# An adaLN, state-space and FFN block on eight cores: inputs modulated on ScalarE, turned drives kept in SBUF, the gate's Silu moved

### Which function is being tuned?

```python
mod = (silu(c) @ wmod).reshape(B, 6, 1, -1)           # sa, ca, ga, sb, cb, gb
h = layernorm(x) * (1 + ca) + sa                      # x: (2, 2048, 128) f32
xi, z = split(h @ W_in.T)                             # 256 + 256 channels
u = silu(depthwise_causal_conv4(xi) + conv_b)
Bmat, Cmat = split(u @ W_x.T)                         # 16 states each
dt = softplus(u @ W_dt.T + b_dt);  A = -exp(A_log)
s_t = exp(dt_t * A) * s_(t-1) + dt_t * B_t * u_t      # scan over 2048 tokens, 256 channels x 16 states
y = (sum_n s_t * C_t + D * u) * silu(z)
x = x + ga' * (y @ W_out.T)                           # ga', gb': sign(g) * max(|g|, 0.25)
h = layernorm(x) * (1 + cb) + sb
x = x + gb' * (gelu(h @ binarized(w1).T + b1) @ binarized(w2).T + b2)
```

### What does the change do?

The modulated inputs of chunks 1 and 2, and the three halo columns behind each, are made by ACT instead of DVE, ahead of the second half's softplus. ACT copies each bank of turned drives to one of two SBUF places (the spent input rows of chunk 2 and the spent `u` of chunk 1), and the DVE step reads it there; PE turns the next drives as soon as the copy is made, 4 steps ahead of their use. The second half of z goes to `bank_c`, after the sums of the second half have been turned; both matmuls of z no longer wait for each other's Silu, and ACT's Silu stage of the gate stands before own decay 10 instead of 3. The name of the change also speaks of the convolution of chunk 1; the diff has no line on it, and the kernel before has it on PE.

```diff
--- before.py
+++ after.py
...
@@ -146,6 +146,7 @@
         head_x = [own_d[:, NSTATE + 4 * (k + 1):NSTATE + 4 * (k + 2), :] for k in range(2)]
         head_o = sz[:, 0, :]
         da_places = [own_d[:, NSTATE + 12 + k, :] for k in range(RING)]
+        d_places = (x_late[:, 0, :], u_odd[:, 0, :])
         part = sb("part", [P, TILES])
         span = sb("span", [P, TILES])
         old = sb("old", [P, TILES])
...
@@ -189,7 +190,7 @@
         x1t_banks = (bank_c, da_ps[:, DA_BANKS - 1, :])
         x1_banks = (bank_b[:, 0:OUT_PART * DM], bank_b[:, OUT_PART * DM:])
         out_banks = (bank_y[:, 0:OUT_PART * DM], bank_a[:, 0:OUT_PART * DM])
-        z_bank = bank_b
+        z_banks = (bank_b, bank_c)
         bc_banks = (da_banks[0][:, 0:P], bank_a[:, 0:P], bank_c[:, 0:P], da_banks[1][:, 0:P])
         bt_banks = (head_sums[:, 0:P], bank_a[:, P:2 * P], bank_c[:, 0:P])
         dt_banks = ((bank_y, bank_c), (bank_b, bank_a), (bank_y, bank_c), (da_banks[0], da_banks[1]))
...
@@ -415,6 +416,18 @@
                 act.wait_ge(S["x_mm"], HALF)
                 act.activation(u[0][:, 0, :], x_banks[0][0], ACT.Silu, bias=convb_c[:, 0:1]).then_inc(S["silu_x"], 1)
 
+            def front_h(c):
+
+                act.wait_ge(S["xt_done"], c + 1)
+                act.activation(h_t[:, c, HALO:HALO + CH], xt_banks[c], ACT.Identity, scale=mod_c[:, CA:CA + 1],
+                               bias=mod_c[:, SA:SA + 1]).then_inc(S["h_ready"], 1)
+
+            def halo_behind(c):
+
+                act.wait_ge(S["keep_r"], 1)
+                act.activation(h_t[:, c + 1, 0:HALO], xt_banks[c][:, CH - HALO:CH], ACT.Identity,
+                               scale=mod_keep[:, 0, c:c + 1], bias=mod_keep[:, 1, c:c + 1]).then_inc(S["halo_done"], 1)
+
             def soft_exp(c, half):
 
                 act.wait_ge(S["dt_mm"], made(c, half))
...
@@ -480,6 +493,15 @@
                 act.activation(own_decay_place(i), dt_own[:, half, :], ACT.Exp, scale=a_c[:, i:i + 1]
                                ).then_inc(S["own_da"], 1)
 
+            def keep_d(k):
+
+                act.wait_ge(S["d_load"], k + 1)
+                if k == 1:
+                    act.wait_ge(S["dtu_done"], made(1, 1))
+                if k >= 2:
+                    act.wait_ge(S["x_done"], (k - 1) * LOAD_STEPS)
+                act.activation(d_places[k % 2], bank_y, ACT.Copy).then_inc(S["d_kept"], 1)
+
             def copy_sums(half):
 
                 act.wait_ge(S["o_sums"], HALF_GROUPS * (half + 1))
...
@@ -504,7 +526,7 @@
                 act.preload_act_table_set(SILU_TABLE)
                 for half in range(HALF):
                     act.wait_ge(S["z_mm"], half + 1)
-                    act.activation(sz[:, half, :], z_bank, ACT.Silu).then_inc(S["silu_z"], 1)
+                    act.activation(sz[:, half, :], z_banks[half], ACT.Silu).then_inc(S["silu_z"], 1)
                 act.preload_act_table_set(EXP_LN_TABLE)
 
             def prior_span():
...
@@ -522,6 +544,8 @@
 
             def beside_steps(q):
 
+                if q == 0:
+                    keep_d(0)
                 if q == PRE_STEPS:
                     silu_stage((1, OWN))
                 if q == PRE_STEPS + 1:
...
@@ -536,6 +560,8 @@
                     soft(1, 1)
                 if q == PRE_STEPS + 6:
                     prior_span()
+                if q % LOAD_STEPS == LOAD_STEPS - 2 and q < STEPS - LOAD_STEPS:
+                    keep_d(q // LOAD_STEPS + 1)
                 if q == HALF_STEPS + 4:
                     copy_sums(0)
 
...
@@ -547,7 +573,7 @@
                     act.activation(w2_abs, w2[:], ACT.Abs).then_inc(S["w_abs"], 1)
                 if i == 4:
                     copy_sums(1)
-                if i == 3:
+                if i == 10:
                     silu_gate()
                 if i == 8:
                     act.wait_ge(S["g_sign"], 1)
...
@@ -579,6 +605,9 @@
             act.activation(a_c, a_c, ACT.Exp).then_inc(S["a_exp"], 1)
             soft(0, 0)
             bc_copy_first()
+            for c in (1, 2):
+                front_h(c)
+                halo_behind(c)
             soft(0, 1)
             head_copy_b()
 
...
@@ -669,12 +698,6 @@
                 dve.tensor_scalar(h_t[:, 1, 0:HALO], h_t[:, 0, CH:CH + HALO], keep_c[:, 0:1], None,
                                   ALU.mult).then_inc(S["halo_done"], 1)
 
-            def halo_behind(c):
-
-                dve.wait_ge(S["keep_r"], 1)
-                dve.tensor_scalar(h_t[:, c + 1, 0:HALO], xt_banks[c][:, CH - HALO:CH], mod_keep[:, 0, c:c + 1],
-                                  mod_keep[:, 1, c:c + 1], ALU.mult, ALU.add).then_inc(S["halo_done"], 1)
-
             def front_dt(c, half):
 
                 dve.wait_ge(S["sp_ln"], made(c, half))
...
@@ -752,13 +775,13 @@
             def step(q):
 
                 half, c, blk, pr = step_parts(q)
-                dve.wait_ge(S["d_load"], q // LOAD_STEPS + 1)
+                dve.wait_ge(S["d_kept"], q // LOAD_STEPS + 1)
                 dve.wait_ge(S["e_done"], q + 1)
                 g = q // HALF
                 if g >= 2:
                     dve.wait_ge(S["o_sums"], g - 1)
                 pair = slice(blk * P + pr * 2 * STRIP, blk * P + (pr + 1) * 2 * STRIP)
-                d = bank_y[:, pair].rearrange("p (j d) -> p j d", j=2)
+                d = d_places[q // LOAD_STEPS % 2][:, pair].rearrange("p (j d) -> p j d", j=2)
                 dve.tensor_tensor(x_places[g % 2][:, 2 * pr:2 * pr + 2, :].rearrange("p j (n d) -> p j n d", n=NSTATE),
                                   e_places[q % E_RING].rearrange("p j (n d) -> p j n d", n=NSTATE),
                                   d.unsqueeze(2).to_broadcast([P, 2, NSTATE, STRIP]), ALU.mult).then_inc(S["x_done"], 1)
...
@@ -939,14 +962,11 @@
             last.then_inc(S["keep_r"], 1)
             dve.wait_ge(S["a_exp"], 1)
             dve.tensor_scalar(a_c, a_c, -1.0, None, ALU.mult).then_inc(S["a_ready"], 1)
+            first_halo()
             dve.wait_ge(S["silu_x"], HALF)
             front_dt(0, 0)
             suffix_sums(0, 0)
             front_dtu(0, 0)
-            first_halo()
-            for c in (1, 2):
-                front_h(c)
-                halo_behind(c)
 
             for q in range(HEAD_STEPS):
                 beside_head(q)
...
@@ -1030,8 +1050,8 @@
                 if half == 0:
                     pe.wait_ge(S["e_done"], STEPS)
                 else:
-                    pe.wait_ge(S["silu_z"], 1)
-                pe.matmul(z_bank, win[:, DI + half * P:DI + (half + 1) * P], h_t[:, OWN, HALO:HALO + CH],
+                    pe.wait_ge(S["carry_done"], HALF)
+                pe.matmul(z_banks[half], win[:, DI + half * P:DI + (half + 1) * P], h_t[:, OWN, HALO:HALO + CH],
                           start=True, stop=True).then_inc(S["z_mm"], 1)
 
             def dt_bias(c, half):
...
@@ -1143,7 +1163,8 @@
                     pe.wait_ge(S["suffix_part"], 1)
                     pe.wait_ge(S["dtu_done"], made(2, 0))
                 else:
-                    pe.wait_ge(S["x_done"], k * LOAD_STEPS)
+                    pe.wait_ge(S["d_kept"], k)
+                    pe.wait_ge(S["dtu_done"], made(c, half))
                 for t in range(TT):
                     last = pe.transpose(bank_y[:, t * P:(t + 1) * P], dtu[c][:, half, t * P:(t + 1) * P], ident[:])
                 last.then_inc(S["d_load"], 1)
...
@@ -1324,17 +1345,17 @@
             sum_group(1)
             proj_dt(1, 1)
             step_group(3)
+            load_d(1)
             for g in range(TT, len(GROUPS)):
                 step_group(g)
                 sum_group(g - 2)
                 if g - 2 == HALF_GROUPS - 1:
                     turn_sums(0)
-                if HALF * g % LOAD_STEPS == 0:
-                    load_d(HALF * g // LOAD_STEPS)
+                if HALF * g % LOAD_STEPS == LOAD_STEPS // 2 and HALF * g < STEPS - LOAD_STEPS:
+                    load_d(HALF * g // LOAD_STEPS + 1)
             sum_group(len(GROUPS) - 2)
             in_z(0)
             sum_group(len(GROUPS) - 1)
-            in_z(1)
             turn_sums(1)
 
             def gate_products():
...
@@ -1368,6 +1389,10 @@
             for i in range(TILES):
                 if i == 8:
                     alpha_sums()
+                if i == 3:
+                    in_z(1)
+                if i == NSTATE:
+                    pe.wait_ge(S["silu_z"], HALF)
                 y_sum(i)
                 if i == NSTATE + 5:
                     pe.wait_ge(S["silu_z"], HALF)
```

More of the change, by code:

```diff
@@ L210, in adaln_mamba_ffn @@
             "head_copied", "head_turned", "head_part", "suffix_done", "span_done", "old_done",
-            "rows_r", "diag_a_r", "bt_mm", "bt_done", "step_mm", "e_done", "x_done", "d_load", "o_sums", "o_copied",
+            "rows_r", "diag_a_r", "bt_mm", "bt_done", "step_mm", "e_done", "x_done", "d_load", "d_kept", "o_sums", "o_copied",
```

### What did one profiled run look like?

How to read it: one execution, slowest core, us unless ns; L and a number is a source line. 1 busy time by engine, 2 the same in 40 slices (tenths; PEclk the granted TensorE clock), 3 DMA queues, 4 the chain that set the end, 5 groups by cost and what they waited for, 6 DMA issues and landing times.

```text
span 185.1 us, 2367 instructions; the slowest of 8 cores (182.8 to 185.1 us)
## 1 busy us (share of the span) xinstructions
PE 168.3 (91%) x761; PEld 69.7 (38%) x761; DVE 143.4 (77%) x233; ACT 112.6 (61%) x154; POOL 112.6 (61%) x113
## 2 busy tenths in 40 slices
PE   7899969999999999996998698873999999998994
PEld 2333334232444443321222123113546333544693
DVE  2579798555699997789898788995799999993700
ACT  2504452449878996757596696979965455530480
POOL 3135992999900000099999999635698799970000
PEclk9979996999999999998799999997599999999999
DMA  4691039991000000899999300000000000000001
GB/s 80 200 294 30 7 63 215 255 321 66 0 4 2 0 0 14 174 262 294 271 326 346 149 0 0 0 0 4 0 0 0 2 2 0 0 0 0 4 0 57
DMA packets 8832, 15.91 MB, mean 86 GB/s; under 512 B 1298, under 2 KB 5363, under 8 KB 8820
## 3 DMA queue, kind: packets, MB, share of 16 engines
q1 hardware_dynamic: 8820, 15.76, 30.6%
HBM read 15.37 MB, written 0.39 MB: 85 GB/s over the span
## 4 chain that ended last, share of the span: by engine, by line
PE 69%; ACT 10%; DVE 9%; POOL 5%; issue 3%; DMA 2%; DVEq 0%; ACTq 0%; POOLq 0%
PE stage_ps L1216 11%; PE ab_ps L1019 7%; PE da_ps L1172 6%; PE stage_ps L1019 5%; PE stage_ps L1193 4%; PE da_ps L1019 4%; PE stage_ps L1065 3%; PE ab_ps L1172 3%; POOL xn L398 3%; ACT xn L468 2%; PE da_ps L1127 2%; DVE front_b L762 2%; PE ab_ps L1065 2%; PE da_ps L1065 2%; DMA front_a<-in_x 2%
## 5 line engine op out<-in xcount | busy, mean ns | idle before, releaser
L387 POOL TENSOR_TENSOR own_d<-dtu,own_d 128x512 f32<-128x512 f32 x32 | 39.6, 1300 | 27.8 <-DMA own_d<-bc_scratch 27.8
L480 ACT ACTIVATE da_ps<-log_odd,cols 128x512 f32<-128x512 f32 x32 | 21.8, 692 | 12.9 <-DVE front_b L791 4.8
L468 ACT ACTIVATE xn<-da_ps 128x1024 f32<-128x1024 f32 x22 | 22.0, 1021 | 4.4 <-PE da_ps L1172 2.2
L1172 PE MATMUL da_ps<-diag_a,dt_pair 32*128 32x512 f32 x96 | 22.5, 658 | 1.2 <-ACT h_all L468 1.2
L378 POOL TENSOR_TENSOR own_d<-dtu,brep 128x512 f32<-128x512 f32 x16 | 19.7, 1281 | 3.3 <-DMA brep<-bc_scratch 3.3
L398 POOL TENSOR_TENSOR xn<-xn,brep 128x512 f32<-128x512 f32 x10 | 12.5, 1267 | 8.3 <-DVE xn L791 8.3
L742 DVE CUSTOM_DVE_ANT_0 own_d<-own_d 128x512 f32<-128x512 f32 x16 | 13.4, 886 | 3.1 <-ACT own_d L442 3.1
L762 DVE TENSOR_TENSOR front_a<-xn,stage_ps 128x1024 f32<-128x1024 f32 x11 | 13.2, 1215 | 1.9 <-PE stage_ps L1148 1.5
L726 DVE TENSOR_TENSOR own_d<-own_d,da_ps 128x1024 f32<-128x1024 f32 x8 | 9.4, 1218 | 5.9 <-ACT own_d L456 5.1
L791 DVE TENSOR_TENSOR_SCAN xn<-da_ps,carry,own_d 128x512 f32<-128x512 f32 x10 | 12.2, 1266 | 2.1 <-ACT da_ps L480 2.0
L762 DVE TENSOR_TENSOR front_b<-xn,stage_ps 128x1024 f32<-128x1024 f32 x11 | 13.1, 1215 | 0.0
(11 more groups left out here) (239 smaller groups left out, 346.5 us busy)
## 6 DMA issues: line engine op xcount, KB each, us to landing
brep<-bc_scratch SPq DMA_DIRECT2D x16, 512.0 KB, 15.5
own_d<-bc_scratch SPq DMA_DIRECT2D x8, 512.0 KB, 12.0
front_a<-in_x SPq DMA_DIRECT2D x2, 256.0 KB, 4.4
x_late<-in_x SPq DMA_DIRECT2D x2, 256.0 KB, 6.1
w<-in_w_t SPq DMA_DIRECT2D x2, 256.0 KB
win<-in_win_t SPq DMA_DIRECT2D x1, 256.0 KB, 5.1
wdt<-in_wdt_t SPq DMA_DIRECT2D x1, 256.0 KB, 4.4
wmod_sb<-in_wmod SPq DMA_DIRECT2D x1, 256.0 KB, 6.4
```

The lines of the kernel that those rows point to most:

```text
L387: pool.tensor_tensor(own_d[:, i, :], dtu[OWN][:, half, :], own_d[:, NSTATE + n, :], ALU.mult).then_inc(S["own_drive"], 1)
L468: act.activation(e_places[q % E_RING], step_banks[step_slot(q)], ACT.Exp).then_inc(S["e_done"], 1)
L480: act.activation(own_decay_place(i), dt_own[:, half, :], ACT.Exp, scale=a_c[:, i:i + 1]).then_inc(S["own_da"], 1)
L1172: last = pe.matmul(step_banks[step_slot(q)][:, k, :], dt_pair[rows, half, first:first + P], diag_a[rows, half * NSTATE:(half + 1) * NSTATE ...
```

### What were the times without the change?

| what | value |
|---|---|
| time, median of 3 runs | 211.11 us (187.84 to 214.55) |
| the profiled execution: its own time | 186.84 us |
| its span on the slowest core | 185.1 us (182.8 to 185.1 over the cores) |
| PE busy | 168.3 us, 91% |
| DVE busy | 143.4 us, 77% |
| ACT busy | 112.6 us, 61% |
| POOL busy | 112.6 us, 61% |

### What did the forecast say?

The prediction took VectorE's steps and GpSimd's own drives, run in turn, to bound the step stage, since the scans need the last step: 186.8 + 29 - 4 = 212 us, 8 times in 10 between 201 and 226.

### What happened to the run time?

The kernel now needs 11.8% more time.

The changed kernel takes 209.35 us (median of 15 runs, 208.52 to 216.4); the kernel before takes 188.67 us beside it (median of 15). Seven of those 15 lie near 212 us, among them the 211.11 us told ahead of the prediction, and one of the changed kernel's, 216.4 us, has two cores at a granted clock of 0.81 and 0.82 where the others have 0.89 to 0.92; without these slow runs the medians are 187.5 us before and 209.3 us changed, which the ratios here compare. The ratio is 1.118, 95% interval 1.115 to 1.122: slower by 12%, inside the forecast range.

A forecast was written before the change was run, and what follows sets the result against it.

The forecast's parts named there:

- The main cause: Step stage: VectorE multiplies with two SBUF inputs and GpSimd's multiplies exclude each other, so 32 own drives and steps take turns.
- The 29 us of the steps: Step stage: drives and 28 remaining steps in turn end at 150.7 us instead of 121.7, 29 us all on the path.
- a full preference for VectorE: Step stage: whichever engine goes first, the sum is nearly the same; only VectorE always going first saves some 6 us.
- The 2 to 3 us of the gate's Silu: Own scans: the Silu with two table loads leaves their front, shrinking 123.5 to 127.3 us without a scan by 2 to 3.
- The 1.5 us of the modulated inputs on ACT: Before the head steps: moving the modulated inputs off VectorE brings about 1.5 us.
- The early loads: Step stage: loading drives early takes three waits of 0.75 us off the steps, swallowed by the exclusion.
- its opposite case, 180 us: Step stage: 3.94 us was a first-use cost, SBUF operands run at 1.2 us beside GpSimd; about 180 us; over 2% faster: 0.07.
- 29 less 4: Whole kernel: 29 us lost in the steps, about 4 us back from the gate's Silu and modulated inputs together.
- A lower PE clock: Step stage: a PE left idle half of the stage may add a little by a lower clock; no size given.

### Why was the prediction right, and where its terms were off?

**The main cause, forecast and shown.** The prediction read one row: before the change, a DVE reduction with two SBUF inputs took 3.94 us while POOL multiplied and 0.67 us otherwise, and ended 0.56 us after POOL. It concluded that such instructions and POOL's multiplies exclude each other, and that the steps, once both their inputs lie in SBUF, would take turns with the 32 own drives that POOL makes in that stage. That is the measured cause of the 12% loss: beside POOL a step went from 1.22 to 2.28 us and the 32 own drives from 39.6 to 64.9 us, and the stage grew from 53.7 to 78.1 us (medians over the cores). Beside a kernel before of 187.36 us, the kernel with the drives of the steps back in PSUM and the rest of the change kept took 184.91 us; with the kept drives as the only change it took 212.09 us; with GpSimd's drives cut to 8 columns the changed kernel took 186.45 us and the kernel before 187.47. The Trainium skill, page "SBUF — State Buffer", section "Who interferes with whom", states this rule: a VectorE instruction with two SBUF inputs contends with a GpSimd instruction that reads SBUF, and the one that issues second is blocked. The traces agree with that rule, both for the steps and for GpSimd's short multiplies (202 against 624 ns).

**The 29 us of the steps.** Mis-sized: it measured 24.3 us as the median of the cores, 26.0 on core 5. The sum took 1.13 us for a step and 1.235 us for a drive, 2.37 us a pair, with 28 steps left. Measured, the pair came every 2.21 us, 0.15 us less than the sum, and 21 of the steps on core 5 took more than 2.2 us. 21 times 0.15 is 3.2 us, about what separates the forecast end of the steps (150.7 us) from the measured one (147.4). That it hardly matters which engine goes first, and that a full preference for VectorE would save some 6 us, was not put to the test: the two alternated.

**The 2 to 3 us of the gate's Silu.** The size was right, the row behind it misread: from the first scan to the end it took 63.4 us before and 60.9 after, 61.3 with the kept drives undone, and still 63.4 with the kept drives alone, so the gain belongs to the rest of the change. The prediction counted 123.5 to 127.3 us as a stretch without a scan. On the slowest core before, three scans ran to 125.32 us, and the wait behind them was 1.98 us:

```profile
121.69 3.63 DVE L791 TENSOR_TENSOR_SCAN xn<-da_ps,carry,own_d 128x512 f32<-128x512 f32 x3
```

How the rest of the 2.5 us comes about was not traced. After the change, three scans run on from 156.19 us beside the first table load, and DVE waits 1.13 us for a decay behind the second (timeline of the changed kernel, core 5):

```profile
156.19 3.62 DVE L814 TENSOR_TENSOR_SCAN front_a<-da_ps,carry,own_d 128x512 f32<-128x512 f32 x3
...
156.45 1.28 ACT L526 ACT_TABLE_LOAD   x1
...
158.85 1.28 ACT L530 ACT_TABLE_LOAD   x1
...
161.91 3.63 DVE L814 TENSOR_TENSOR_SCAN front_b<-da_ps,carry,own_d 128x512 f32<-128x512 f32 x3 [1.13 <-ACT da_ps L493]
```

**The 1.5 us of the modulated inputs on ACT.** Wrong: it brought nothing. The first step starts at 66.4 us instead of 66.2, and at 66.0 with the kept drives undone, against a spread of 2 us over the cores. VectorE's time was saved, and it became a wait. Before, it made the modulated inputs of chunks 1 and 2 from 25.08 us and went straight on to the product behind the second half's softplus; after, ACT made them ahead of that softplus, and VectorE waited for it (core 5, first before, then changed):

```profile
25.08 0.80 DVE L663 TENSOR_SCALAR h_all<-ab_ps,mod_c 128x512 f32<-128x512 f32 x1
...
26.89 0.68 DVE L681 SCALAR_TENSOR_TENSOR stage_ps<-front_b,stage_ps 128x512 f32<-128x512 f32 x1
```

```profile
27.12 0.69 DVE L704 SCALAR_TENSOR_TENSOR stage_ps<-front_b,stage_ps 128x512 f32<-128x512 f32 x1 [3.13 <-ACT front_b L442]
```

On all 8 cores of the changed kernel this wait is 2.7 to 3.1 us, where no core shows one at this product before; the first reduction starts at 46.1 us before and after (medians). The step that failed is taking VectorE's time saved as the path's time, without asking what the instructions behind it wait for.

Where the head did run ahead, the exclusion that the prediction had found took the gain back. On core 5 the first reduction started 2.7 us earlier than the one of 47.89 us before, and was held until POOL had made its last drive (31.61 + 19.76 = 51.37 us):

```profile
45.17 6.75 DVE L765 CUSTOM_DVE_ANT_0 own_d<-own_d 128x512 f32<-128x512 f32 x1 [3.12 <-ACT own_d L455]
...
52.77 0.67 DVE L765 CUSTOM_DVE_ANT_0 own_d<-own_d 128x512 f32<-128x512 f32 x1
```

```profile
31.61 19.76 POOL L379 TENSOR_TENSOR own_d<-dtu,brep 128x512 f32<-128x512 f32 x16 [2.92 <-DMA brep<-bc_scratch]
```

It ended at 51.92 us, where that of before ended at 51.83. POOL's start hangs on a DMA (31.54 and 31.61 us on core 5).

**The early loads.** The prediction let the exclusion swallow three waits of 0.75 us (on core 5 two were 0.75 us and one 0.51), and no run speaks against that; but it counted them as a gain in its opposite case, 180 us. That case, tried by cutting GpSimd's drives to 8 columns, came to 186.45 us, 1.5 us over the change without the kept drives. The stage took 54.7 us there and 53.7 in the kernel before: taking the waits off VectorE did not shorten it.

**Together.** 29 less 4 was forecast on 186.8 us, which gives 212; 24.3 less 2.5 was measured by the stages, and 209.3 against 187.5 us, 21.8 us, by the runs. That the forecast came within 3 us is in part luck: the steps were put 4.7 us too high, and the 1.5 us of the modulated inputs, which did not come, took some of that back.

A lower PE clock was named as a possible extra. It is there. From 90.7 to 121 us on core 5, first before, then changed, the rows give the length of the stretch, then the busy us (and instructions) of PE, of its weight loads, of DVE, ACT and POOL, then the granted clock and the share and rate of the DMA:

```profile
90.70:121.00 30.30, 27.03 (x198) 7.48 (x198) 27.04 (x25) 23.11 (x26) 27.91 (x23) 1.00 0.43 142
```

```profile
90.70:121.00 30.30, 18.61 (x106) 5.28 (x104) 30.30 (x15) 14.81 (x17) 30.30 (x15) 0.77 0.45 148
```

PE was busy for 18.6 of 30.3 us instead of 27.0, and its granted clock was 0.77 of full speed on average, a mix of the two levels of 2.4 and 1.2 GHz (1.00 from 106 to 110 us, 0.50 from 119 to 123). At the upper level the eight sums of a step group took 1.07 us, at the lower 1.93. Most of them end inside DVE's longer steps; at the change of halves DVE waited 2.15 us for them (PE and DVE of the changed kernel, core 5):

```profile
108.38 1.07 PE L1214 MATMUL stage_ps<-front_a,b_t 128*32 128x512 f32 x8 [2.07 <-DVE front_a L785]
...
121.73 1.93 PE L1214 MATMUL stage_ps<-front_a,b_t 128*32 128x512 f32 x8 [1.96 <-DVE carry L796]
```

```profile
123.83 1.23 DVE L785 TENSOR_TENSOR front_a<-h_all,x_late 128x1024 f32<-128x1024 f32 x1 [2.15 <-PE stage_ps L1214]
```

How much of the 24.3 us is due to the clock was not measured by itself. It goes with the exclusion: with GpSimd's drives cut, the mean granted clock of the cores was back at 0.95 to 0.98, where the changed kernel has 0.90 to 0.92.

### What carries over to other kernels?

Before an operand of a VectorE instruction moves from PSUM to SBUF, look at what GpSimd does in that stretch: with the second input in SBUF beside 32 GpSimd multiplies, each step of 1.22 us became one of 2.28 us, and the kernel lost 12%. One long row of the trace before, with its end beside the end of GpSimd's queue, was enough to see it coming. And time taken off an engine shortens nothing when another engine sets when its next instruction can start: work moved from VectorE to ScalarE came back as a wait of 2.7 to 3.1 us for ScalarE, and on the one core where a reduction started 2.7 us earlier it took 2.8 us longer.

### What did the runs show of the hardware?

- Once both engines queue without a gap, they alternate, at 2.21 us a pair; alone, steps follow each other at 1.13 us and POOL's multiplies at 1.24. But a single DVE instruction can wait much longer than one of POOL's: 3.94 and 6.75 us on core 5, three and five of POOL's multiplies of 1.24 us, while the same reduction on core 0 of the kernel before got through in 1.49 us. On five of the 8 cores, before and after the change, the first reduction ended some 0.55 us after POOL's last multiply; on the other three it got in between. What decides this was not tried.
- The exclusion holds in both directions and for a small POOL instruction too: POOL's multiply of 8 columns went from 202 to 624 ns on average beside steps with two SBUF inputs.
- Engines kept out count as busy. In the changed kernel DVE and POOL show 24.5 and 25.4 us more busy time, POOL for the same work and DVE for slightly less.
